# Attention mix with the probabilities as the stationary operand, and row maxima turned together with the queries

## The chip, the cores and the metric

One Trainium2 chip, all eight cores. Each core works on two sequences of the batch of 16 and exchanges nothing with the others. The metric is the device time in microseconds of the slowest core; the median of the runs is compared.

## What is computed

```
x = L0(x, cond)                      # RMS norm, gain and shift from a quantised projection of cond
h = ada_norm(x, cond)                # layer norm, then scale and shift from cond
q, k, v = heads(h @ wq + bq), heads(h @ wk + bk), heads(h @ wv + bv)     # 16 heads of 16
q, k = rotary(q), rotary(k)
scores = einsum('bhqd,bhkd->bhqk', q, k) / sqrt(16);  masked keys -> -inf
attn = softmax(scores);  out = einsum('bhqk,bhkd->bhqd', attn, v)
x = x + out @ wo + bo
h = ada_norm(x, cond)
x = x + gelu(h @ w1 + b1) @ w2 + b2  # 256 -> 1024 -> 256
```

x is 16 x 256 x 256 in float32. A core has 2 sequences (b) of 256 tokens, each in 2 tiles (t) of 128 tokens.

## The kernel before

The program is written by hand, engine by engine; what an engine does stands in the order of its block, and semaphores order the engines among each other. TensorE (PE) does all products, VectorE (DVE), ScalarE (ACT) and GpSimd (POOL) the rest. Large products are made of fp32r halves (hi and lo, three products); the softmax part uses plain f32 for the probabilities and values.

After the projections and the rotary step each head's queries and keys lie token-major in `tok`: 64 slots a head, four times 16, of which the first 16 are free for a row maximum (slot 0, `ROW_MAX`) and a mask term (slot 1, `ROW_MASK`), and the others hold the hi and lo parts. `stack` (L1034 on PE, L506 and L772 for the copies out of PSUM) turns two heads at a time into `stk`, features on partitions.

Attention runs over 8 groups G of four heads h (`GROUPS`, `HG`): 4 for each sequence. The loop on PE starts at `for G in range(1, GROUPS + 1)` and is skewed over several groups. For a group:

- `scores_for_max(G, h)` makes the scores with queries on partitions (`s1`), and DVE reduces them: `maxima(G, h)` (L782) writes the negated maximum of each query into a column of `nmax`.
- `maxima_t(G)` (L1079) turns `nmax` by two PE transposes into `mb[0]`, and ACT copies four rows of it, one for each head, into the maximum's row of `stk` (`put_maxima`, L527). Then the second product of the same queries and keys has the maximum subtracted already.
- `scores(G, h)` makes the scores again with keys on partitions (`s2`), and ACT takes the exponential into `prob` (`exp`, L520).
- `mix(G, t)` multiplies with the values, keys t. The stationary operand is `val`, 32 columns wide a head (16 values, a one for the row sum, 15 zeros), the moving operand 256 columns of `prob`; the four heads go to four strips of 32 partitions of `po`.
- `normalise(G)` on DVE: a 32 x 32 block transpose of `po` to `mixT` (L797, `mix_turned`, which frees `po` for the next group), the reciprocal of the sums (L801), the product into `mixN` (L807), and after every second group a transpose back into `on_raw` (L815). POOL splits that in hi and lo (`split_mix`, L346, L348); the last pack is split by DVE (`split_last_mix`, L824, L826).
- `project_out(b, t)` multiplies with `wo`: for sequence 0 in iterations 6 and 7 of the loop, for sequence 1 behind the second half of `ff1(0, ...)`.

After the loop PE has the last scores, the turned features of sequence 0 (`transpose_in`, L972), `mix` of group 6, the first two units of the hidden layer `ff1(0, i)`, `mix` of group 7, the other two, the output projection of sequence 1, and then the rest of the feed-forward layer of both sequences. Every product is recorded under the helper's line L954. `keep_warm(n)` puts n products of ones where nothing else is to be done.

Of the kernel before, what the change touches and what calls it, by code (L numbers as in the profile page):

```python
# [16 lines left out]
P = 128  # L17
# [30 lines left out]

MAX_ROW = [SLOT * (h % 2) + SLOT // 2 * (h // 2) for h in range(HG)]
# [33 lines left out]
def build(nc, x_in, cond, cond_t, mask, wproj_t, rows_early, rows_late, vecs, bias_row, rope, ident_in,  # L83
          wqkv_in, wo_in, ada1_in, ada2_in, w1_in, w2_in, out):
    with ExitStack() as ctx:
# [56 lines left out]
        rsum = sb("rsum", [P, 2, SEQ // VW])  # L142
# [54 lines left out]
        s2_done, exped, pv_done, mix_turned = sem("s2_done"), sem("exped"), sem("pv_done"), sem("mix_turned")  # L197
# [32 lines left out]
        WO_IN = {GROUPS - 2: range(NP - 1), GROUPS - 1: range(NP - 1, NP)}  # L230

        def score_bank(G, h):

            return (s1 if G == GROUPS - 1 and h < 2 else s2)[:, h % 2]

# [53 lines left out]
        def _(pool):  # L289
# [7 lines left out]
            gp.memset(nmax[:].bitcast(F32), 0.0).then_inc(zeroed, 1)  # L297
            gp.memset(tok[:, :, :, :, 0:HD].bitcast(F32), 0.0).then_inc(zeroed, 1)
            gp.memset(val[:, :, :, HD:VW], 0.0).then_inc(zeroed, 1)
            pool.wait_ge(zeroed, 9)  # L300
# [15 lines left out]
            def mask_rows(b):  # L316
                if b:

                    pool.wait_ge(tq_done, 8)
                for t in range(NT):  # L320
                    T = b * NT + t
                    gp.tensor_copy(tok[:, t, 1, :, ROW_MASK:ROW_MASK + 1],
                                   mask_b[:, T:T + 1].rearrange("p (o e) -> p o e", o=1).to_broadcast([P, NH, 1])).then_inc(slots_ready, 1)
# [39 lines left out]
            def upper_k():  # L363
# [4 lines left out]
                slots = tok[:, 0].rearrange("p a h (s e) -> p a h s e", e=HD)  # L368
                src = qk[:, 0].rearrange("p (a h o e) -> p a h o e", a=2, o=1, e=HD)[:, 1].to_broadcast([P, NH, 2, HD])
                gp.tensor_copy(slots[:, 1, :, UPPER_SLOTS[1], :], src).then_inc(hi_ready[1][1], 1)  # L370

            def lower(b, t, a):
# [3 lines left out]
                slots = tok[:, t].rearrange("p a h (s e) -> p a h s e", e=HD)  # L376
                src = qk[:, t].rearrange("p (a h e) -> p a h e", a=2, e=HD)[:, a]
                gp.tensor_tensor(slots[:, a, :, LOWER_SLOT[a], :], src, slots[:, a, :, 1, :].bitcast(F32),  # L378
# [38 lines left out]
            gp.memset(tok[:, :, 0, :, ROW_MASK:ROW_MASK + 1].bitcast(F32), 1.0).then_inc(slots_ready, 1)  # L417
            gp.memset(tok[:, :, 1, :, ROW_MAX:ROW_MAX + 1].bitcast(F32), 1.0).then_inc(slots_ready, 1)
# [19 lines left out]
            for i in range(2):  # L438
                lower_weight("1", i)
            split_mix(0)  # L440
            for i in range(2, W_QUARTERS):
                lower_weight("1", i)
            for p in range(1, NP):
                split_mix(p)
                if p == 1:
                    for i in range(2):
                        lower_weight("2", i)
            for i in range(2, W_QUARTERS):
                lower_weight("2", i)
# [10 lines left out]
        def _(act):  # L460
# [27 lines left out]
            def upper(b, t):  # L488

                if b == 0 and t == 0:  # L490
                    act.wait_ge(zeroed, 9)
                if b:

                    act.wait_ge(tq_done, 8)
                slots = tok[:, t].rearrange("p a h (s e) -> p a h s e", e=HD)
                src = qk[:, t].rearrange("p (a h o e) -> p a h o e", a=2, o=1, e=HD)
                for a in range(1 if b and t == 0 else 2):
                    act.wait_ge(summed[b][t][a], 1)
                    nc.scalar.copy(slots[:, a, :, UPPER_SLOTS[a], :], src[:, a].to_broadcast([P, NH, 2, HD])).then_inc(hi_ready[b][a], 1)  # L499
# [64 lines left out]
            for G in range(GROUPS):  # L564
# [5 lines left out]
                if G:  # L570
                    exp(G - 1, 2)
                    exp(G - 1, 3)
# [6 lines left out]
                exp(G, 1)  # L579
                stack(1, stacks[early:])  # L580
# [3 lines left out]
            exp(GROUPS - 1, 3)  # L584
            for b in range(NB):
# [14 lines left out]
        def _(dve):  # L600
# [128 lines left out]
            def lower_k(t):  # L729
                dve.wait_ge(hi_ready[0][1], t + 1)  # L730
                slots = tok[:, t].rearrange("p a h (s e) -> p a h s e", e=HD)
                src = qk[:, t].rearrange("p (a h e) -> p a h e", a=2, e=HD)
                v.tensor_tensor(slots[:, 1, :, 2, :], src[:, 1], slots[:, 1, :, 1, :].bitcast(F32),
# [18 lines left out]
            def values(b):  # L752
                dve.wait_ge(v_done, b + 1)
                if b == 0:
                    dve.wait_ge(zeroed, 9)
# [19 lines left out]
            def maxima(G, h):  # L775
                dve.wait_ge(s1_done, HG * G + h + 1)
                if G == 0:
                    dve.wait_ge(zeroed, 9)
                if G >= 2:
                    dve.wait_ge(mt_done, G - 1)  # L780
                c = MAX_ROW[h]
                v.tensor_reduce(nmax[:, G % 2, :, c:c + 1], s1[:, h % 2], AX.X, ALU.max, negate=True).then_inc(maxed, 1)  # L782

            def normalise(G):
# [3 lines left out]
                dims = slice(HD * side, HD * (side + 1))  # L788
                blocks = mixT[:, G % 2].rearrange("p (c e) -> p c e", e=VW)
                pack = mixN[:, p % 2].rearrange("p (c e) -> p c e", e=VW)  # L790
                recip = rsum[:, G % 2].rearrange("p (c o) -> p c o", o=1)

                def turn():
# [3 lines left out]
                    v.transpose(mixT[:, G % 2], po[:, 0]).then_inc(mix_turned, 1)  # L797

                def invert():
# [560 lines left out]
```

## Time and profile before

| | us |
|---|---|
| median of 3 runs | 117.53 (117.48 to 124.51) |
| the profiled execution | 117.29 |
| span of its slowest core (5) | 115.4 |
| spans of the eight cores | 113.4 to 115.4 |
| mean granted clock of the cores | 0.909 to 1.000 |
| PE busy, of the span | 99.5 (86%) |
| DVE, ACT, POOL busy | 81.6, 64.8, 48.7 |

The profile is of core 5, if no other core is named, and its times run from the start of the span. PE is the matmul part of TensorE and PEld its weight loads, which overlap with PE. A duration of a matmul in the records holds the time in the pipeline, so a row of several overlaps with the next; how fast a kind of work goes is read from one start to the next. The clock is TensorE's granted clock: 1.00 is 2.4 GHz and 0.50 is 1.2 GHz.

### The profile page before, as it was taken

How to read it: one execution, taken by the hardware profiler on the slowest of the kernel's cores; microseconds unless marked ns; L12 is line 12 of the kernel's file. 1: busy time of each engine (PE TensorE's matmuls, PEld its weight loads, DVE VectorE, ACT ScalarE, POOL GpSimd, SP SyncE). 2: the span in 40 equal slices, each digit the busy share in tenths (PEclk: the TensorE clock that was granted, in tenths of full speed). 3: DMA queues.
4: the chain of work that ended last, by engine and by line, in shares of the span. 5: the costliest groups of instructions: out<-in, count | busy, mean ns of one | idle time of the engine just before them, and what ended most of it. 6: DMA issues, size and time to landing. Idle time of an engine off the chain costs nothing.

```text
span 115.4 us, 2082 instructions; the slowest of 8 cores (113.4 to 115.4 us)
## 1 busy us (share of the span) xinstructions
PE 99.5 (86%) x718; PEld 78.2 (68%) x718; DVE 81.6 (71%) x200; ACT 64.8 (56%) x143; POOL 48.7 (42%) x73
## 2 busy tenths in 40 slices
PE   3849940399998999999999999999779999999990
PEld 3648930279677875668655766565439799999990
DVE  2909657884199997687978896969775496569711
ACT  4046052237036297788996986968987792335200
POOL 8544029822044354745992066099380037500000
PEclk9999975555899999999999999999999999999999
DMA  3789989610900000000000000000000000020011
GB/s 106 175 59 230 357 240 238 216 57 0 348 24 0 0 0 0 3 6 0 3 0 0 0 6 0 0 0 9 0 0 0 0 6 3 0 76 15 0 51 45
DMA packets 4931, 6.56 MB, mean 57 GB/s; under 512 B 948, under 2 KB 3510, under 8 KB 4920
## 3 DMA queue, kind: packets, MB, share of 16 engines
q1 hardware_dynamic: 4356, 6.33, 19.4%
q10 hardware_dynamic: 564, 0.08, 0.5%
q8 instruction: 6, 0.10, 0.3%
q14 instruction: 5, 0.04, 0.1%
HBM read 5.89 MB, written 0.52 MB: 56 GB/s over the span
## 4 chain that ended last, share of the span: by engine, by line
PE 67%; DMA 10%; DVE 7%; ACT 5%; issue 5%; POOL 3%; SPq 1%; ACTq 0%; POOLq 0%; DVEq 0%
PE s L954 29%; PE mb L954 18%; DMA prob<-in_wqkv 10%; PE po L954 9%; PE mb L1034 4%; PE s L1034 3%; PE mb L1079 2%; ACT prob L520 2%; DVE qk L727 1%; ACT stk L527 1%; DVE xh L704 1%; DVE rot L746 1%; POOL wqkv_lo L408 1%; DVE rot L748 1%; PE s L972 1%
## 5 line engine op out<-in xcount | busy, mean ns | idle before, releaser
L782 DVE TENSOR_REDUCE nmax<-s 128x2 fp32r<-128x512 f32 x32 | 21.2, 685 | 4.6 <-PE s L954 4.0
L954 PE MATMUL s<-stk 64*128 64x256 f32 x128 | 20.7, 317 | 1.3 <-ACT stk L527 0.6
L954 PEld LDWEIGHTS s<-stk 64*128 64x128 f32 x128 | 13.9, 185 | 9.7 <-issue 5.8
L520 ACT ACTIVATE prob<-s 128x512 f32<-128x512 f32 x32 | 17.6, 603 | 1.9 <-PE s L954 1.7
L527 ACT CAST stk<-mb 1x256 fp32r<-1x256 f32 x32 | 11.6, 364 | 4.4 <-PE mb L1079 4.1
L954 PE MATMUL mb<-w_hi,stk 128*128 128x256 f32 x64 | 11.8, 281 | 0.0
L954 PEld LDWEIGHTS mb<-w_hi,stk 128*128 128x128 f32 x64 | 10.0, 188 | 0.0
L593 ACT ACTIVATE prob<-s,vec 128x256 f32<-128x256 f32 x16 | 7.1, 471 | 5.0 <-PE s L954 5.0
L954 PE MATMUL po<-prob,val 128*32 128x256 f32 x128 | 9.8, 390 | 0.0
L954 PE MATMUL s<-ones_r 128*128 128x256 f32 x33 | 8.0, 419 | 2.0 <-POOL ones_r L292 2.0
L954 PE MATMUL s<-h_hi,w_hi 128*128 128x256 f32 x32 | 8.5, 288 | 0.8 <-ACT prob L520 0.8
L954 PE MATMUL mb<-w_lo,stk 128*128 128x256 f32 x32 | 8.9, 280 | 0.0
L954 PEld LDWEIGHTS s<-ones_r 128*128 128x128 f32 x33 | 7.4, 327 | 2.0 <-POOL ones_r L292 2.0
L954 PE MATMUL s<-h_hi,w_lo 128*128 128x256 f32 x32 | 8.3, 280 | 0.0
L499 ACT CAST tok<-qk 128x512 fp32r<-128x512 f32 x7 | 4.0, 616 | 5.6 <-POOL qk L361 5.4
L954 PEld LDWEIGHTS s<-h_hi,w_hi 128*128 128x128 f32 x32 | 6.0, 188 | 1.4 <-ACT prob L520 1.0
L972 PE MATMUL s<-ident,xh 128*128 128x128 f32 x4 | 1.1, 435 | 6.4 <-DVE xh L704 6.4
L954 PE MATMUL s<-h_lo,w_hi 128*128 128x256 f32 x32 | 6.6, 286 | 0.0
L378 POOL TENSOR_TENSOR tok<-qk,tok 128x256 fp32r<-128x256 f32 x6 | 4.5, 758 | 4.7 <-ACT tok L499 4.7
L704 DVE TENSOR_SCALAR xh<-X,mv,rstd 128x256 f32<-128x256 f32 x8 | 5.0, 661 | 2.0 <-POOL rstd L314 2.0
L346 POOL CAST on_hi<-on_raw 128x256 fp32r<-128x256 f32 x3 | 1.2, 396 | 11.8 <-DVE on_raw L815 11.8
L954 PEld LDWEIGHTS s<-h_hi,w_lo 128*128 128x128 f32 x32 | 6.1, 189 | 0.0
(176 smaller groups left out, 239.2 us busy)
## 6 DMA issues: line engine op xcount, KB each, us to landing
ada_both<-in_ada SPq DMA_DIRECT2D x2, 512.0 KB, 11.0
w_raw<-in_w SPq DMA_DIRECT2D x1, 1024.0 KB, 14.0
wp_both<-in_w SPq DMA_DIRECT2D x1, 1024.0 KB, 6.0
prob<-in_wqkv SPq DMA_DIRECT2D x1, 768.0 KB, 11.7
wp_both<-in_wproj_t SPq DMA_DIRECT2D x1, 512.0 KB, 3.7
X<-in_x SPq DMA_DIRECT2D x2, 256.0 KB, 9.2
rows<-in_rows_late SPq DMA_DIRECT2D x1, 384.0 KB, 11.4
prob<-in_wo SPq DMA_DIRECT2D x1, 256.0 KB, 11.5
```

The lines of the kernel that those rows point to most:

```text
L346: gp.tensor_copy(hi, on_raw[:, p % 2]).then_inc(on_upper, 1)
L378: gp.tensor_tensor(slots[:, a, :, LOWER_SLOT[a], :], src, slots[:, a, :, 1, :].bitcast(F32), ALU.subtract).then_inc(tok_k_ready[b] if a el ...
L499: nc.scalar.copy(slots[:, a, :, UPPER_SLOTS[a], :], src[:, a].to_broadcast([P, NH, 2, HD])).then_inc(hi_ready[b][a], 1)
L520: nc.scalar.activation(prob[:, G % 2, h], score_bank(G, h), ACT.Exp, scale=1.0 / float(np.sqrt(HD))).then_inc(exped, 1)
L527: a = nc.scalar.copy(stk[r:r + 1, 0, 2 * gr + h // 2, seq(b)], mb[0][c:c + 1, 0])
L593: nc.scalar.activation(g[:, m, seq(b)], F1_BANK[b][m // 2][:, m % 2 * SEQ:(m % 2 + 1) * SEQ], ACT.Gelu, bias=vec[:, V_F1 + m:V_F1 + m + 1] ...
L704: a = v.tensor_scalar(xh[:, T], X[:, T], mv[:, n, T, 0:1], rstd[:, n, T:T + 1], ALU.subtract, ALU.mult)
L782: v.tensor_reduce(nmax[:, G % 2, :, c:c + 1], s1[:, h % 2], AX.X, ALU.max, negate=True).then_inc(maxed, 1)
L954: return nc.tensor.matmul(o, lhs, rhs, start=start, stop=stop, skip_group_check=True)
L972: a = nc.tensor.transpose(dst[k][:, t * P:(t + 1) * P], src[:, b * NT + t, k * P:(k + 1) * P], ident[:])
L1034: ins = nc.tensor.transpose(STK_BANK[b][u][:, i * P:(i + 1) * P], tok[:, t, a, c:c + 2].rearrange("p h e -> p (h e)").bitcast(F32), ident[:])
L1079: a = nc.tensor.transpose(mb[0][:, 0, t * P:(t + 1) * P], nmax[:, G % 2, t, :].bitcast(F32), ident[:])
```

## The change

The products of probabilities and values are turned round, and so is what follows them:

- `mix(G, t)`: the stationary operand is a block of `prob`, 128 keys by 128 queries, the moving operand the 17 columns of the values (`val` loses its 15 zeros). Each head and each tile of queries is a product of its own, and the result (`mixed`, in `po`) has queries on partitions.
- `normalise(G)`: reciprocal and product straight from PSUM into `mix_n`; no transposes on DVE. `scaled_mix` frees `po`.
- `turn_mix(p)`, new on PE: after every second group two PE transposes of `mix_n` into a bank of `mb`, waited for by `keep_mix(p)`, new on ACT, which copies it to `on_raw` (p = 0, 1, 2), or by DVE's `split_last_mix`, which reads PSUM (p = 3).
- `maxima(G, h)` writes the negated maximum into slot 0 of the token-major queries. `maxima_t(G)` turns those queries a second time, four transposes, and `put_maxima(G)` copies all 128 partitions of the two pairs of heads over `stk` in one instruction. So the queries have their own `tok_q` for each sequence; the keys stay in `tok_k`.
- The order of `project_out` for sequence 0, of POOL's splits and of ACT's copies follows: the weights' lower halves come ahead of all splits on POOL.
- `nmax`, `mixT` and `mixN` and the zeroing of `nmax` and of the values' padding are gone.

```diff
-        tok = sb("tok", [P, NT, 2, NH, SLOT], F32R)
+        tok_q, tok_k = sb("tok_q", [P, NB, NT, NH, SLOT], F32R), sb("tok_k", [P, NT, NH, SLOT], F32R)
-        val = sb("val", [P, TT, NH, VW])
-        nmax = sb("nmax", [P, 2, NT, P], F32R)
+        val = sb("val", [P, TT, NH, HD + 1])
-        mixT = sb("mixT", [P, 2, SEQ])
-        mixN = sb("mixN", [P, 2, SEQ])
+        mix_n = sb("mix_n", [P, 2, NT, P])
...
+        TURN_BANK = [mb[2][:, 0], mb[2][:, 1], mb[0][:, 1], mb[0][:, 0]]
+        mixed = po[:, 0, 0:NT * HG * (HD + 1)].rearrange("p (t h e) -> p t h e", t=NT, h=HG)
...
+            def keep_mix(p):
+                act.wait_ge(on_turned, p + 1)
+                if p >= 2:
+                    act.wait_ge(on_split, p - 1)
+                nc.scalar.copy(on_raw[:, p % 2], TURN_BANK[p]).then_inc(on_ready, 1)
             def put_maxima(G):
                 b, gr = divmod(G, NG)
                 act.wait_ge(mt_done, G + 1)
-                for h in range(HG):
-                    r, c = SLOT * (h % 2) + ROW_MAX, MAX_ROW[h]
-                    a = nc.scalar.copy(stk[r:r + 1, 0, 2 * gr + h // 2, seq(b)], mb[0][c:c + 1, 0])
-                a.then_inc(max_added, 1)
+                nc.scalar.copy(stk[:, 0, 2 * gr:2 * gr + 2, seq(b)],
+                               flat(mb[0]).rearrange("p (i n) -> p i n", i=2)).then_inc(max_added, 1)
...
-                v.tensor_reduce(nmax[:, G % 2, :, c:c + 1], s1[:, h % 2], AX.X, ALU.max, negate=True).then_inc(maxed, 1)
+                v.tensor_reduce(tok_q[:, b, :, head, ROW_MAX:ROW_MAX + 1], s1[:, h % 2], AX.X, ALU.max, negate=True).then_inc(maxed, 1)
...
-                    v.transpose(mixT[:, G % 2], po[:, 0]).then_inc(mix_turned, 1)
-                    v.reciprocal(recip, blocks[:, :, HD:HD + 1]).then_inc(rsum_ready, 1)
+                    v.reciprocal(recip, mixed[:, :, :, HD:HD + 1]).then_inc(rsum_ready, 1)
...
-                    v.tensor_tensor(pack[:, :, dims], blocks[:, :, 0:HD], recip.to_broadcast([P, SEQ // VW, HD]),
-                                    ALU.mult).then_inc(scaled_mix, 1)
-                        v.transpose(on_raw[:, p % 2], mixN[:, p % 2]).then_inc(on_ready, 1)
+                    v.tensor_tensor(kept, mixed[:, :, :, 0:HD], recip.to_broadcast([P, NT, HG, HD]), ALU.mult).then_inc(scaled_mix, 1)
...
-                dve.wait_ge(on_ready, PACKS)
-                raw = on_raw[:, (PACKS - 1) % 2]
+                dve.wait_ge(on_turned, PACKS)
+                raw = TURN_BANK[PACKS - 1]
...
-                for t in range(NT):
-                    a = nc.tensor.transpose(mb[0][:, 0, t * P:(t + 1) * P], nmax[:, G % 2, t, :].bitcast(F32), ident[:])
+                b, gr = divmod(G, NG)
+                for i in range(2):
+                    for t in range(NT):
+                        c = HG * gr + 2 * i
+                        a = nc.tensor.transpose(mb[0][:, i, t * P:(t + 1) * P],
+                                                token_major(b, t, 0)[:, c:c + 2].rearrange("p h e -> p (h e)").bitcast(F32), ident[:])
...
                     if G >= 1:
-                        pe.wait_ge(mix_turned, G)
+                        pe.wait_ge(scaled_mix, G)
                 for j in range(HG):
-                    a = mm(po[VW * j:VW * (j + 1), 0, :], val[:, b * NT + t, gr * HG + j, :], prob[:, G % 2, j, t, :],
-                           t == 0, t == NT - 1)
+                    for to in range(NT):
+                        a = mm(mixed[:, to, j], prob[:, G % 2, j, t, to * P:(to + 1) * P], val[:, b * NT + t, gr * HG + j, :],
+                               t == 0 and j == 0 and to == 0, t == NT - 1)
...
+            def turn_mix(p):
+                pe.wait_ge(scaled_mix, SIDES * (p + 1))
+                if p:
+                    pe.wait_ge(on_ready, p)
+                for t in range(NT):
+                    a = nc.tensor.transpose(TURN_BANK[p][:, t * P:(t + 1) * P], mix_n[:, p % 2, t], ident[:])
+                a.then_inc(on_turned, 1)
```

PE in the loop, from the turned keys of one iteration to the maxima of the next (s1 are the scores for the maxima, s2 those for the exponentials, mb0 the turned maxima). A row counts the program's instructions; f32 products are two each in the trace. Before:

```order
L954 MATMUL s1<-stk 128x256 x2
L1034 MATMUL mb1<-ident,tok 128x128 x4
L954 MATMUL po<-prob,val 32x256 x4
L954 MATMUL s2<-stk 128x256 x4
L954 MATMUL s1<-stk 128x256 x2
L954 MATMUL po<-prob,val 32x256 x4
L954 MATMUL s1<-stk 128x256 x2
L1079 MATMUL mb0<-ident,nmax 128x128 x2
```

and after:

```order
L927 MATMUL s1<-stk 128x256 x2
L1007 MATMUL mb1<-ident,tok_k 128x128 x4
L927 MATMUL po<-val,prob 128x17 x8
L927 MATMUL s2<-stk 128x256 x4
L927 MATMUL s1<-stk 128x256 x2
L927 MATMUL po<-val,prob 128x17 x8
L927 MATMUL s1<-stk 128x256 x2
L1055 MATMUL mb0<-ident,tok_q 128x128 x4
```

Each call of the mix has eight products of 17 columns for four of 256, and the maxima come by four transposes of the queries for two of `nmax`; the rest stands as it stood.

PE ahead of the output projection of sequence 1 (`po<-wo_hi,on_hi`), behind the last hidden products of sequence 0. Before:

```order
L954 MATMUL s2<-h_hi,w1_lo 128x256
L954 MATMUL s2<-h_hi,w1_hi 128x256
L954 MATMUL s2<-h_hi,w1_lo 128x256
L954 MATMUL s2<-h_lo,w1_hi 128x256 x2
L954 MATMUL po<-wo_hi,on_hi 128x256
L954 MATMUL po<-wo_lo,on_hi 128x256
```

and after:

```order
L927 MATMUL s2<-h_hi,w1_lo 128x256
L927 MATMUL s2<-h_hi,w1_hi 128x256
L927 MATMUL s2<-h_hi,w1_lo 128x256
L927 MATMUL s2<-h_lo,w1_hi 128x256 x2
L1078 MATMUL mb0<-ident,mix_n 128x128 x2
L927 MATMUL po<-wo_hi,on_hi 128x256
L927 MATMUL po<-wo_lo,on_hi 128x256
```

Two transposes of the scaled mix (`mix_n`) now stand between the last hidden product and the output projection, which waits for the split of what they turn.

DVE in the fourth and fifth group, where it finishes the mix of earlier groups among the maxima (L782, later L785). Before:

```order
L797 STREAM_TRANSPOSE mixT<-po 128x256
L801 RECIPROCAL rsum<-mixT 128x8
L782 TENSOR_REDUCE nmax<-s1 128x2
L807 TENSOR_TENSOR mixN<-mixT,rsum 128x8x16
L782 TENSOR_REDUCE nmax<-s1 128x2 x3
L797 STREAM_TRANSPOSE mixT<-po 128x256
```

and after:

```order
L798 RECIPROCAL rsum<-po 128x8
L777 CAST stk<-mb1 128x4x128
L804 TENSOR_TENSOR mix_n<-po,rsum 128x8x16
L785 TENSOR_REDUCE tok_q<-s1 128x2 x2
L777 CAST stk<-mb2 128x4x128
L785 TENSOR_REDUCE tok_q<-s1 128x2 x2
L798 RECIPROCAL rsum<-po 128x8
```

The block transpose ahead of the reciprocal is gone, the product has moved up to it, and one copy of turned queries or keys (`stk<-mb1`) stands between the two.

## Rows read from the trace of the kernel before

**Rows 1.** The page: busy time of the engines, PE's clock in 40 slices

```profile
PE 99.5 (86%) x718; PEld 78.2 (68%) x718; DVE 81.6 (71%) x200; ACT 64.8 (56%) x143; POOL 48.7 (42%) x73
...
PEclk9999975555899999999999999999999999999999
```

**Rows 2.** Windows of core 5: stretch, length, busy time of each engine, clock, DMA share

```profile
61.64:66.19 4.55, 4.55 (x43) 2.98 (x44) 3.90 (x8) 4.01 (x9) 0.00 (x0) 1.00 0.00 0
...
80.30:86.60 6.30, 4.78 (x45) 2.54 (x44) 4.74 (x14) 5.66 (x14) 3.92 (x6) 1.00 0.01 3
```

**Rows 3.** Timeline of one and a half groups: start, duration, instructions, count, idle before

```profile
60.57 0.64 PE L954 MATMUL po<-prob,val 128*32 128x256 f32 x8
...
61.14 0.50 PE L954 MATMUL s<-stk 64*128 64x256 f32 x2
...
61.57 0.44 PE L1079 MATMUL mb<-ident,nmax 128*128 128x128 f32 x2
...
61.94 0.99 PE L954 MATMUL s<-stk 64*128 64x256 f32 x8
...
63.42 1.09 PE L1034 MATMUL mb<-ident,tok 128*128 128x128 f32 x8
...
64.44 0.75 PE L954 MATMUL s<-stk 64*128 64x256 f32 x6
64.53 0.59 ACT L506 CAST stk<-mb 128x512 fp32r<-128x512 f32 x1
...
68.85 1.38 PE L954 MATMUL s<-stk 64*128 64x256 f32 x6
```

**Rows 4.** The mix's matmuls (duration, first and last start), then timeline at the loop's end

```profile
L954 PE MATMUL po<-prob,val x128: 379/379/403, 55.5 to 90.5; 128*32 128x256 f32 x128
...
80.71 1.49 ACT L527 CAST stk<-mb 1x256 fp32r<-1x256 f32 x4 [0.27 <-PE mb L1079]
...
82.25 1.61 PE L954 MATMUL s<-stk 64*128 64x256 f32 x8 [0.57 <-ACT stk L527]
...
84.38 1.07 PE L954 MATMUL po<-prob,val 128*32 128x256 f32 x16
...
86.59 0.36 PE L954 MATMUL s<-h_hi,w_hi 128*128 128x256 f32 x1 [0.83 <-ACT prob L520]
```

**Rows 5.** The modulation's weight loads and matmuls: duration min/median/max, first and last start

```profile
L954 PEld LDWEIGHTS s<-condT,ada_both x16: 188/192/192, 13.6 to 15.3; 128*128 128x128 f32 x16
L954 PE MATMUL s<-condT,ada_both x16: 169/251/251, 13.7 to 15.3; 128*128 128x2 f32 x16
```

**Rows 6.** DVE's groups of the mix by form: count, busy us, mean ns

```profile
L797 DVE STREAM_TRANSPOSE mixT<-po 128x256 f32<-128x256 f32 x8 | 3.5, 442 | 3.4 <-PE po L954 3.4
...
L807 DVE TENSOR_TENSOR mixN<-mixT,rsum 128x128 f32<-128x128 f32 x8 | 2.5, 318 | 0.1
...
L801 DVE RECIPROCAL rsum<-mixT 128x8 f32<-128x8 f32 x8 | 1.6, 202 | 0.2
...
L826 DVE TENSOR_TENSOR on_lo<-on_raw,on_hi 128x256 fp32r<-128x256 f32 x1 | 0.4, 426 | 0.0
...
L824 DVE CAST on_hi<-on_raw 128x256 fp32r<-128x256 f32 x1 | 0.3, 293 | 0.0
```

**Rows 7.** Windows of core 5 around the first fall of the clock

```profile
13.60:15.50 1.90, 1.90 (x19) 1.90 (x17) 1.88 (x7) 0.00 (x0) 0.00 (x0) 1.00 1.05 357
15.50:16.00 0.50, 0.08 (x1) 0.00 (x0) 0.31 (x3) 0.41 (x1) 0.00 (x0) 1.00 0.85 213
16.00:17.00 1.00, 0.00 (x0) 0.00 (x0) 0.00 (x0) 1.00 (x2) 0.50 (x1) 0.50 0.69 164
```

**Rows 8.** Windows of core 0 at the loop's end, and its mix of group 6

```profile
79.00:82.30 3.30, 2.61 (x25) 1.43 (x22) 2.56 (x11) 2.97 (x8) 1.59 (x3) 1.00 0.02 5
82.30:85.70 3.40, 3.40 (x23) 1.57 (x22) 1.98 (x5) 2.52 (x6) 2.36 (x3) 0.50 0.00 0
...
83.69 1.94 PE L954 MATMUL po<-prob,val 128*32 128x256 f32 x16
```

More of the change, by code:

```diff
@@ L437, in _ @@
             add_row(1, R_BO, xh_ready, bo_added)
[L438 to L443, printed above, removed]
-                split_mix(p)
[L445 to L449, printed above, removed]
+            for n in "12":
+                for i in range(W_QUARTERS):
+                    lower_weight(n, i)
+            for p in range(NP):
+                split_mix(p)
             inverse_std(1, 0, mv2_ready, rstd2_s, rstd2_ready)
@@ L498, in upper @@
                     act.wait_ge(summed[b][t][a], 1)
-                    nc.scalar.copy(slots[:, a, :, UPPER_SLOTS[a], :], src[:, a].to_broadcast([P, NH, 2, HD])).then_inc(hi_ready[b][a], 1)
+                    if a and b:
+                        act.wait_ge(tq_done, 8)
+                    nc.scalar.copy(slots(b, t, a)[:, :, UPPER_SLOTS[a], :], src[:, a].to_broadcast([P, NH, 2, HD])).then_inc(hi_ready[b][a], 1)
             def stack(b, units):
@@ L571, in _ @@
                     exp(G - 1, 2)
+                if G == GROUPS - 2:
+                    keep_mix(1)
+                if G:
                     exp(G - 1, 3)
@@ L584, in _ @@
             exp(GROUPS - 1, 3)
+            keep_mix(PACKS - 2)
             for b in range(NB):
@@ L777, in maxima, with invert @@
                 if G == 0:
[L778 to L781, printed above, removed]
-                v.tensor_reduce(nmax[:, G % 2, :, c:c + 1], s1[:, h % 2], AX.X, ALU.max, negate=True).then_inc(maxed, 1)
+                    dve.wait_ge(zeroed, 8)
+                b, head = G // NG, G % NG * HG + h
+                v.tensor_reduce(tok_q[:, b, :, head, ROW_MAX:ROW_MAX + 1], s1[:, h % 2], AX.X, ALU.max, negate=True).then_inc(maxed, 1)
             def normalise(G):
                 p, side = divmod(G, SIDES)
[L788 to L793, printed above, removed]
+                kept = mix_n[:, p % 2].rearrange("p t (h s e) -> p t h s e", h=HG, s=SIDES)[:, :, :, side]
+                recip = rsum[:, G % 2].rearrange("p t (h o) -> p t h o", o=1)
+                def invert():
                     dve.wait_ge(pv_done, G + 1)
@@ L914, in _ @@
                 if G >= 3:
-                    turn()
+                    invert, scale = normalise(G - 3)
+                    invert()
                 stack(1, STACKED_IN.get(G, ())[1:])
                 if G >= 3:
-                    invert()
-                if G == GROUPS - 2:
-                    for finish in pending:
-                        finish()
-                    pending = ()
+                    scale()
             residual(0)
@@ L926, in _ @@
             norm_mean(1, 0, bn2_s, mv2_ready)
[L927 to L930 removed]
+            invert, scale = normalise(GROUPS - 3)
             invert()
+            scale()
             norm_apply(1, 0, rstd2_ready, xh2_ready)
[L933 to L934 removed]
             affine(0, 1)
@@ L1259, in _ @@
                     stack(1, stacks[:1])
-                if GROUPS - 2 <= G < GROUPS:
-                    project_out(0, 0, WO_IN[G])
+                if G == GROUPS - 2:
+                    turn_mix(0)
                 if G == GROUPS - 1:
-                    project_out(0, 1, WO_IN[G])
+                    project_out(0, 0, range(NP - 1, NP))
+                    project_out(0, 1)
                 if G % 2 == 0:
@@ L1280, in _ @@
                 if G == GROUPS - 2:
-                    project_out(0, 1, WO_IN[G])
+                    turn_mix(1)
+                    project_out(0, 0, range(NP - 1))
             scores(GROUPS - 1, 2)
@@ L1288, in _ @@
             keep_warm(WARM["hidden"], mb[0][:, 0])
+            turn_mix(PACKS - 2)
             for i in range(2):
@@ L1294, in _ @@
                 ff1(0, i, F1_BANK[0][i])
+            turn_mix(PACKS - 1)
             for t in range(NT):
```

70 lines of the change are left out of this document (24 added, 46 removed).

## The prediction

> **What bounds the kernel now.** I read the page first [rows 1]: TensorE (PE) is busy 86% of a 115.4 us span, and its clock row shows full speed from the eleventh slice on. VectorE (DVE) and ScalarE (ACT) are busy 71% and 56%. Then the attention loop by windows [rows 2]: one pass over a group of four heads, from 61.64 to 66.19, takes 4.55 us with PE busy for all of it, while DVE has 3.90 and ACT 4.01 us. So in the loop PE sets the pace with the two others close behind it; they make it wait only in places. Those that I count: in each of two groups six score matmuls take 1.38 us, not 0.75 [rows 3], and at the loop's end, 80.3 to 86.6, PE has 4.78 us of work in 6.30 [rows 2], held by four one-row copies of 1.49 us and by 0.83 us before the first hidden matmul; eight score matmuls there take 1.61 us [rows 4] against 0.99 elsewhere [rows 3]. A change that adds work to PE is therefore paid almost in full, and one that frees DVE or ACT is worth the waits just named. The profiled execution took 117.29 us, 1.9 more than its span and 0.2 under the median of 117.53; sums below are made on the span, and 1.9 is added at the end.
>
> **The new mix (PE).** Before, a call of mix(G, t) is four matmuls with a 32-column stationary block each, side by side in four column strips of the array; f32 makes each two instructions. The eight start at 60.57 and the next work starts at 61.14: 0.57 us a call [rows 3]. Its 128 instructions are 16 such calls; the last four are two pairs of 16 instructions, 1.07 us each with the drain [rows 4], of which I count 1.00. In all 12 x 0.57 + 2 x 1.00 = 8.8 us. After, a call is eight matmuls with a full 128 x 128 f32 block of probabilities as stationary operand and 17 moving columns, so 16 instructions, 256 in all, each with its own weight load and none side by side with another. The trace has the same shape once: the modulation matmuls, 128 x 128 f32 stationary with 2 moving columns. Sixteen loads start from 13.6 to 15.3 and sixteen matmuls from 13.7 to 15.3, 1.7/15 = 113 ns and 1.6/15 = 107 ns apart [rows 5]. Seventeen columns instead of 2 are small against that if they pass behind the next load. Bounds: 106 ns, just under the lower of the two, and 128 ns, from eight f32 transposes that take 1.02 us from their start to the next work's [rows 3] and stream 128 columns. I take 112, by the loads: 256 x 0.112 = 28.7 us, **+19.9** (+18.3 to +24.0). That a head's values are 17 columns and no longer 32 gives nothing back, since the load is what is paid.
>
> **Maxima (PE, ACT, DVE).** maxima_t turns the whole token-major queries, 4 transposes for 2, x8: 16 more transposes at 0.11 us, **+1.8** us on PE (eight take 1.09 us and two 0.44, so (1.09 - 0.44)/6 = 0.108; up to 1.02/8 = 0.128 [rows 3]). On ACT four copies of 1.49 us become one copy of 128 x 512, which the same engine does in 0.59 [rows 3, 4]: 0.9 us less a group, all beside PE work except at the loop's end. DVE's reduce writes elsewhere and costs the same.
>
> **Turning the mix back.** DVE drops eight transposes of 0.44 us [rows 6] and four of the same size in the other direction, about 5.3 us; none was what PE waited for in the middle of the loop, so nothing comes of it there. PE gains turn_mix: 4 x 2 transposes, 0.37 us a call from 61.57 to the next start at 61.94 [rows 3], **+1.5**. ACT gains three copies of 128 x 256, each less than the 0.59 of a copy twice that size, in place of the 0.9 that it is spared a group. The removed memsets on POOL stand before a wait for ScalarE's rounding and are worth nothing. Output projection of sequence 0 is moved, not changed.
>
> **Waits that go.** With PE some 2.7 us longer a group, DVE and ACT are ready in time: 2 x 0.63 for the six score matmuls, 6.30 - 4.78 = 1.5 at the end, and 1.61 - 0.99 = 0.6 inside the eight score matmuls there. The mix of group 6 now takes 3.6 us and covers the affine step and the rounding that the hidden matmuls wait for. Together **-3.4** (0 to -4.5).
>
> **Waits that come.** mix(G) now waits until DVE has scaled the group before from PSUM, reciprocal 0.20 and product 0.32, where it waited for a 0.44 transpose [rows 6]: the same within 0.2 us. Behind it in PE's queue stand the second score pair and the maxima of the next group. Once, in group 4, DVE's stack cast now stands between reciprocal and product, 0.4 us. At the end turn_mix(3) stands directly ahead of project_out(1, 0), which needs both halves of the split: the two transposes with their drain are 0.44, of which 0.37 is counted above, the cast 0.29 and the subtraction 0.43 [rows 3, 6], with four hand-offs of some 0.08 us, 1.1 us; before, 3.1 us of hidden matmuls lay over this. With 0.4 before the transposes of sequence 0's features: **+1.9**.
>
> Sum at full clock: 19.9 + 1.8 + 1.5 - 3.4 + 1.9 = +21.7, a span of 137.1 and a time of 139.0 us.
>
> **The clock.** TensorE's clock is not given with being busy. In 13.60 to 15.50 PE and its weight loads are busy 1.90 of 1.90 us, at full clock, and nearly all of it is that 2-column work; half a microsecond after its end, at 16.0, the granted clock is 0.50 (1.2 GHz), with PE idle for only 0.42 us [rows 7]. On core 0 the clock fell at 82.3, in a stretch of narrow score matmuls and mix in which PE was busy 2.61 of 3.30 us; in the 3.4 us after that it stood at half, and the 16 instructions of a mix took 1.94 us, not 1.07 [rows 8]. Core 5 passed the same place without a fall. So before the change the loop's end is already close to where the clock goes. After it, half of PE's time in each group (32 of the new instructions, 3.6 of about 7.3 us) is loads with 17 columns behind each. I expect the clock to fall within some microseconds of the first mix and to stay low until the hidden matmuls; that a few us of dense work bring it back is what core 0 shows, where it was at half for 3.4 us only. Everything on PE then takes twice as long, the waits for others less.
>
> The stretch from the first mix at 55.5 to the first hidden matmul at 86.6 is 31.1 us [rows 3, 4]. Of the +21.7 it gets 12 x (1.79 - 0.57) = 14.6, then 3.6 - 1.0 = 2.6 for group 6, six maxima 1.3, three turns 1.1, -3.4 and +0.8: 48.1 us at full clock. At half clock it is 96. Of this second 48.1 I take off 5 for the part run before the fall and 3 for hand-offs that don't stretch, and add 1.7 for 3.4 us of dense work at half clock until it is back: +41.8. The slowest of eight cores sets the time. Span 137.1 + 41.8 = 178.9, **time 181 us**. Its own range is 160 (the clock comes back for one or two stretches of transposes and scores) to 190 (it falls again in the mix of group 7, amid the hidden matmuls).
>
> **Rivals.** (1) The clock holds, because PE is never idle in the new loop; the windows of before speak for it as far as no fall stands in the body of the loop on core 5, the 13.6 to 16.0 stretch against it. 139 us (136 with the lower bound of the load and -4.5 for waits, 147 with the upper one and no wait removed). The Trainium skill ("TensorE: Matmul & The Clock Gate", Why this matters for your kernels) says that to keep the clock one avoids long gaps in which PE is idle. By that rule the new loop, without gaps, keeps its clock and this rival is the result; against it stand [rows 7], where the work before the fall had no gap. (2) The clock is lost for part of the loop only, rising in each stretch with many transposes and scores: the added time is a third to two thirds of 42, 153 to 167 us. (3) Not slower: the weight loads are pulled so far ahead that a 17-column pair costs much less than the load's own 112 ns. Outside the mix the change is worth 1.8 + 1.5 - 3.4 + 1.9 = +1.8, so with the 8.8 us of the old mix the new one would have to cost under (8.8 - 1.8 + 2.3)/256 = 36 ns an instruction to end within 2% of before, and 27 for no change at all. Sixteen such loads in a row at 112 speak against it: about 117 us. That the relief of ACT and DVE outweighs it has no ground in [rows 2], where PE is full.
>
> **How the numbers follow.** Clock lost for nearly the whole loop 0.62, 181 us; lost in part 0.14; holds 0.20, 139 us; not slower 0.04. The range goes from 136, inside the case that the clock holds, to 190. About 2% is what a measurement tells from no change; slower by more 0.96, within it 0.03, faster 0.01.
>
> **What would show it.** Right: 256 mix instructions with 128 x 128 loads about 112 ns apart where the clock is full and about 215 where it is half; PEclk at 5 from about 58 us until the hidden matmuls; ACT and DVE idle half of each group; a gap of about 1 us before the output projection of sequence 1. Wrong: PEclk at 9 through the loop (then 139), or loads much closer than 100 ns at full clock, or PE idle in the loop for DVE's product.

## The result, and the profile after

The changed kernel took 171.6 us (median of 4 runs, 170.81 to 171.83) against 117.98 for the kernel before on the same chip (4 runs, 117.48 to 124.51): 1.456 times as long, 95% interval 1.445 to 1.467. The ratio leaves out executions in a slower state that programs on all eight cores fall into at times, the one of 124.51 us among them. The forecast was 181.0 us, with 160 to 190 as the range of its own case.

The page of the changed kernel, here of core 7, the slowest, read as in [rows 1] (a group's row has its busy us and mean ns of one, then the engine's idle us before it and what ended them):

```profile
span 169.7 us, 2329 instructions; the slowest of 8 cores (164.4 to 169.7 us)
PE 156.5 (92%) x870; PEld 140.0 (83%) x870; DVE 76.4 (45%) x188; ACT 59.5 (35%) x122; POOL 47.3 (28%) x72
...
PE   5879189989999999999999999999999999799993
...
PEclk9999999999999995555555555555555585899999
...
L927 PEld LDWEIGHTS po<-val,prob 128*128 128x128 f32 x256 | 49.4, 297 | 2.2 <-issue 2.0
L927 PE MATMUL po<-val,prob 128*128 128x17 f32 x256 | 50.2, 347 | 0.1
L785 DVE TENSOR_REDUCE tok_q<-s 128x2 fp32r<-128x512 f32 x32 | 21.4, 688 | 23.4 <-PE s L927 23.2
```

Read the PE row and the PEclk row together. From the sixteenth slice to the 32nd TensorE is at 9 in its own row and at 5 in the clock's: it never stops working, and works at 1.2 GHz. VectorE's 32 maxima now have 23.4 us of idle time before them, nearly all of it (23.2) waiting for score matmuls. The mix has become the costliest group of the page.

The same by windows, core 7, the columns as in [rows 2]:

```profile
core 7: us, PE busy (x) PEld busy (x) DVE busy (x) ACT busy (x) POOL busy (x), PEclk, DMA share, GB/s
55.90:63.74 7.84, 7.78 (x68) 7.12 (x68) 4.78 (x9) 4.47 (x9) 7.84 (x8) 1.00 0.00 1
63.74:68.79 5.05, 5.05 (x26) 4.23 (x25) 1.10 (x2) 0.66 (x2) 5.05 (x5) 0.50 0.01 3
66.58:79.49 12.91, 12.91 (x61) 11.54 (x62) 3.77 (x7) 3.35 (x6) 2.42 (x2) 0.50 0.00 0
...
97.00:132.00 35.00, 34.88 (x165) 32.17 (x165) 8.76 (x27) 9.10 (x18) 3.13 (x6) 0.50 0.00 0
153.56:167.00 13.44, 13.44 (x112) 13.27 (x112) 8.02 (x22) 4.33 (x10) 1.29 (x1) 1.00 0.09 30
```

The first mix starts at 55.9. In the 7.84 us up to the fall at 63.74 PE is busy for 7.78, and the clock falls behind that, not behind a wait. The pass that was 4.55 us long in [rows 2], from one group's turned maxima to the next, is 12.91 us here (66.58 to 79.49). All eight cores lost the clock between 57.7 and 64.1 us. On seven of them it came back for 3.4 us, at 81.5 to 85.7, and went again, and on three of these (cores 0, 5 and 6) once more at 103 to 105 us. Core 0:

```profile
core 0: us, PE busy (x) PEld busy (x) DVE busy (x) ACT busy (x) POOL busy (x), PEclk, DMA share, GB/s
76.00:83.87 7.87, 7.87 (x39) 7.05 (x39) 3.01 (x5) 1.82 (x4) 0.00 (x0) 0.50 0.00 0
83.87:87.28 3.41, 3.36 (x32) 3.16 (x30) 1.19 (x3) 1.79 (x4) 0.00 (x0) 1.00 0.00 0
87.28:104.35 17.07, 17.07 (x83) 15.10 (x82) 3.87 (x7) 3.61 (x7) 1.12 (x2) 0.50 0.00 1
```

On the chain that ended last (start, duration, engine, tile and line; core 7) the end of the loop answers to [rows 4]:

```profile
118.68 3.54 PE po L927 x16
...
124.59 6.64 PE po L927 x32
...
132.06 4.39 PE s L927 x24
136.45 4.36 PE po L927 x32
140.82 5.17 PE s L927 x24
```

A call of 16 lasts 3.5 us, 220 ns an instruction, and a pair of calls 6.64, 208 ns each. The hidden matmuls of the kernel before, on the same chain of its core 5:

```profile
86.59 3.24 PE s L954 x24
...
90.83 3.07 PE s L954 x24
```

They take 4.39 and 5.17 us now, since the clock comes back only in the course of the first 24, at 135.4, goes again at 138.8 with the mix of group 7 and returns at 145.7. And in the timeline, ahead of the output projection of sequence 1:

```profile
145.81 0.38 PE L1078 MATMUL mb<-ident,mix_n 128*128 128x128 f32 x2
147.26 0.36 PE L927 MATMUL po<-wo_hi,on_hi 128*128 128x256 f32 x1 [1.07 <-DVE on_lo L815]
```

### The profile page after: what moved, and what is told of

It is laid out like the page before. It is cut to its first block, busy times and chain, and to the rows that moved or that the text cites. A ratio compares the mean times of both kernels' runs of the same rounds, so it can differ in the third digit from the quotient of the medians.

```text
span 169.7 us, 2329 instructions; the slowest of 8 cores (164.4 to 169.7 us)
## 1 busy us (share of the span) xinstructions
PE 156.5 (92%) x870; PEld 140.0 (83%) x870; DVE 76.4 (45%) x188; ACT 59.5 (35%) x122; POOL 47.3 (28%) x72
## 4 chain that ended last, share of the span: by engine, by line
PE 76%; DVE 8%; DMA 7%; POOL 3%; issue 2%; ACT 1%; SPq 1%; DVEq 0%; POOLq 0%
PE po L927 30%; PE s L927 23%; PE mb L927 11%; DMA prob<-in_wqkv 7%; PE mb L1055 4%; PE mb L1007 3%; PE s L1007 2%; DVE xh L709 2%; DVE stk L824 1%; PE mb L945 1%; DVE qk L732 1%; PE mb L1078 1%; POOL rstd L317 1%; DVE rot L751 1%; POOL wqkv_lo L410 1%
## 5 line engine op out<-in xcount | busy, mean ns | idle before, releaser
L927 PEld LDWEIGHTS po<-val,prob 128*128 128x128 f32 x256 | 49.4, 297 | 2.2 <-issue 2.0
L927 PE MATMUL po<-val,prob 128*128 128x17 f32 x256 | 50.2, 347 | 0.1
L785 DVE TENSOR_REDUCE tok_q<-s 128x2 fp32r<-128x512 f32 x32 | 21.4, 688 | 23.4 <-PE s L927 23.2
L927 PE MATMUL s<-stk 64*128 64x256 f32 x128 | 23.3, 403 | 0.2 <-DVE tok_q L785 0.2
L927 PEld LDWEIGHTS s<-stk 64*128 64x128 f32 x128 | 16.3, 260 | 5.4 <-issue 3.1
L526 ACT CAST stk<-mb 128x512 fp32r<-128x512 f32 x8 | 4.7, 586 | 24.2 <-PE mb L1055 24.2
L927 PE MATMUL s<-h_hi,w_hi 128*128 128x256 f32 x32 | 10.8, 348 | 0.0
L927 PE MATMUL s<-h_hi,w_lo 128*128 128x256 f32 x32 | 10.5, 341 | 0.0
L1055 PE MATMUL mb<-ident,tok_q 128*128 128x128 f32 x32 | 7.5, 376 | 0.0
L927 PEld LDWEIGHTS s<-h_lo,w_hi 128*128 128x128 f32 x32 | 6.5, 247 | 0.0
```

The source lines that it names most:

```text
L526: nc.scalar.copy(stk[:, 0, 2 * gr:2 * gr + 2, seq(b)], flat(mb[0]).rearrange("p (i n) -> p i n", i=2)).then_inc(max_added, 1)
L785: v.tensor_reduce(tok_q[:, b, :, head, ROW_MAX:ROW_MAX + 1], s1[:, h % 2], AX.X, ALU.max, negate=True).then_inc(maxed, 1)
L927: return nc.tensor.matmul(o, lhs, rhs, start=start, stop=stop, skip_group_check=True)
L1055: a = nc.tensor.transpose(mb[0][:, i, t * P:(t + 1) * P], token_major(b, t, 0)[:, c:c + 2].rearrange("p h e -> p (h e)").bitcast(F32), ide ...
```

## The experiments

The theory (A): the change costs twice. Each float32 block of probabilities costs the time of its load, whatever streams behind it; and with 17 columns behind each load TensorE, though never idle, loses its full clock. Twelve kernels were run. Each group was run on one chip with the kernel before beside it (117.4 to 117.7 us).

**More columns, the same instructions (e1, e2, e5).** The moving operand is widened by neighbouring heads' values, whose sums stand in columns that nobody reads; W is 2, 3 and, cut to 64 columns, 4.

```
-        mixed = po[:, 0, 0:NT * HG * (HD + 1)].rearrange(...)
+        mixed = flat(po)[:, 0:NT * HG * W * (HD + 1)].rearrange(...)
...
-                        a = mm(..., val[:, b * NT + t, gr * HG + j, :],
+                        a = mm(..., val[:, b * NT + t, gr * HG + j:gr * HG + j + W, :].rearrange("p h e -> p (h e)"),
```

51 columns:

> The changed kernel, with one edit: the moving operand of each of the 256 matmuls of the mix is 51 columns wide instead of 17 (the head's own 17 and those of the next two heads, whose sums nobody reads). Instructions, loads, waits and order stay as they are. Theory A (the change costs twice: the load of a 128x128 float32 block, about 107 ns at the full clock, sets the pace of the mix, and the clock falls because 17 columns behind each load keep TensorE's array nearly idle while its instructions follow without a gap): the clock stays at 1.00 from 58 us to the end, a mix call of 16 stays at 1.7 to 1.9 us, since 51 columns still end before the next load does, and the kernel takes 136 to 142 us. Rival B (the clock falls for what the loads themselves draw, or for the waits around the mix): the clock falls at 58 to 64 us as in the changed kernel and the time stays at 168 to 174 us. Rival C (the matmul, not the load, sets the pace): the pace grows with the columns, a call takes 3 us or more, and the time is over 160 us.

34 columns:

> The same edit at a smaller dose: 34 columns instead of 17 (the head's own and those of one neighbour, whose sums nobody reads). Theory A: the pace of the mix stays at 106 to 112 ns per instruction at the full clock; the clock stays at 1.00 for all or most of the loop; 136 to 150 us. Rival B: no difference from the changed kernel, 168 to 174 us. Rival C: a call of 16 takes over 2.3 us at the full clock.

64 columns:

> The moving operand of the mix at 64 columns (the head's own 17 and 47 of the next three heads, whose sums nobody reads), else as the run with 51 columns. There, cores that kept the clock had spans of 134 to 135 us, and a call of 16 lasted 1.72 to 1.96 us as with 17 columns; but at least one core in every execution lost the clock for a while. Theory A (two costs, loads at 107 ns and a clock that follows how many columns TensorE's array is given): with 64 columns all eight cores hold 1.00 in the loop, calls last 1.7 to 2.1 us, and the kernel takes 135 to 139 us in nearly every execution, with a spread of some 2 us instead of 27. Rival B2 (loads of 128x128 float32 back to back lower the clock by themselves, and columns only delay it): some cores fall below 0.95 again and the time is 142 us or more.

Measured: 34 columns 169.3 us (167.86 to 172.1); 51 columns 150.2 us, anywhere from 142.58 to 169.15; 64 columns 138.16 us (137.59 to 139.15), 1.174 times the kernel before (1.169 to 1.179). For 34 and 51 columns the spread of single cores says more than the medians. One execution of 51 columns, spans and mean clocks:

```profile
core 1: 137.2 us, clock 0.998
...
core 3: 148.4 us, clock 0.897
core 4: 133.4 us, clock 0.936
...
core 7: 147.3 us, clock 0.896
```

(Core 4's low mean is from 8.6 to 25.7 us, ahead of the loop.) In another execution seven cores ended after 133.9 to 138.8 us and one, at a mean clock of 0.784, after 167.4: one program, 28.6 us and more between that core and the others. With 64 columns the loop held 1.00 on seven cores and dipped on one, from 72.8 to 76.2. On core 3 of that run, which never lost the clock, the chain shows what the loads cost by themselves:

```profile
61.43 1.73 PE po L928 x16
...
63.88 1.97 PE po L928 x16
...
99.89 3.52 PE po L928 x32
103.80 2.89 PE s L928 x24
106.69 3.52 PE po L928 x32
```

Calls of 16 last 1.73 to 1.97 us with 64 columns as with 17 (1.89 and 1.69 in the changed kernel before its clock fell), 3.52/32 = 110 ns an instruction: the load sets the pace and the columns are free. That speaks against B (loads, or waits, lower the clock by themselves: the same loads at 64 columns keep it, but for one dip of 3.4 us; B2's 142 us was reached by no execution) and settles C (the matmul sets the pace). A's dose was wrong twice: I had 34 columns at 136 to 150 us, and the clock fell on all eight cores; I had 51 columns at 136 to 142 us with the clock at full, and it fell on four of the eight (cores 3, 5, 6 and 7) of the execution shown.

**The two parts of the change apart (e3, e4).** e3 is the kernel before with the diff's lines of mix, normalise, turn_mix, keep_mix and their orders; e4 the kernel before with tok_q and tok_k, the maxima in their slots, four transposes and one copy. (e4's values are stored 17 wide, to find room for tok_q, and its loads read 32 columns across two heads.)

> The kernel before with the mix part of the change alone (probabilities stationary, reciprocal and scale straight from the mix's bank, packs turned by TensorE, the orders that go with it); the maxima keep their old way over one transposed row per head and four narrow ScalarE copies. Theory A: nearly all of the loss is here, 168 to 175 us, clock falling at 57 to 65 us. Rival D (the turned maxima, with four transposes in place of two on the chain of every group, carry a real part of it): at most 160 us.

> The kernel before with the maxima part of the change alone (maxima written into the token-major queries, four transposes, one ScalarE copy of 128x512 in place of four of one row); the mix stays as it was, with 32 stationary columns of values. Theory A: within 2% of the kernel before, 116 to 120 us, with the clock at 1.00 in the loop: eight times some 0.25 us more of transposes against some 0.9 us less on ScalarE, of which little lay on the path. Rival D: over 120.5 us.

Measured: the mix part alone 168.6 us (166.09 to 169.25), the maxima part alone 117.00 us, 0.998 times the kernel before (0.993 to 1.003). Of the 53.6 us that the change costs, the mix part alone has 51.2 (168.6 against the 117.4 beside it); the maxima cost nothing that can be measured where the loop keeps its clock. What the other 2.4 us are isn't shown: the two were not measured beside each other, and the added transposes run at half clock in the changed kernel. D falls.

**The wait at the end (e6).** On the kernel with 64 columns:

```
-            for i in range(2, MF // 2):
-                ff1(0, i, F1_BANK[0][i])
-            turn_mix(PACKS - 1)
+            ff1(0, 2, F1_BANK[0][2])
+            turn_mix(PACKS - 1)
+            ff1(0, 3, F1_BANK[0][3])
```

> The kernel with 64 columns, with the turn of the last pack moved ahead of the last unit of hidden matmuls instead of behind it, so that the two VectorE steps that split the pack lie beside those 24 matmuls and not between the turn and the output projection. Theory A: the wait of 1.07 us in front of the output projection of sequence 1 goes, and with it 0.7 to 1.2 us of the time against the kernel with 64 columns. Rival E (something else is late at that point, so that the wait is only renamed): under 0.3 us.

Measured: 136.99 us against 138.16, 1.17 us less (1.162 times the kernel before, 1.157 to 1.166). The stall was worth its 1.07 us on the path.

**Half of the instructions (e7).** `for to in range(NT)` in mix becomes `for to in range(1)`, which leaves out the products of the second 128 queries.

> The changed kernel (17 columns), with the mix of the second 128 queries left out: 128 loads and 128 matmuls instead of 256; all that follows works on what stands in the bank for those queries, so half of the mixed values are not computed. Theory A: the pace stays at 106 to 112 ns per instruction at the full clock, so 128 fewer are worth 13.7 us of the 134 us span at the full clock (120 us); the calls that starve the array are half as long, so the clock is lost on some cores or on none, 122 to 150 us, and more than in proportion is won against 171.6. Rival F (half of the loss is the loads and half is fixed, whatever their number): 144 to 150 us with the clock falling at the first mix on every core as before.

Measured: 143.38 us (1.219, 1.211 to 1.227), 28.2 less than the changed kernel for 128 instructions. At full clock they are worth 128 x 0.11 = 14 us, so as much again came from the clock. My number held, my statement on the clock did not: it fell on all eight cores between 59.8 and 63.7, and was back for good at 107.6 to 112.3.

```profile
PEclk9999999999999999965555555555555699999999
...
L927 PEld LDWEIGHTS po<-val,prob 128*128 128x128 f32 x128 | 24.4, 286 | 2.1 <-issue 1.8
```

F's statement on the clock is the one that held, and its 144 to 150 us lay inside my own range and was missed by 0.6 us, so the time by itself doesn't part the two. What speaks against a fixed half is the sum: it would have given back the 14 us of the loads alone, and 28 came. What the low clock costs shrinks with the work that it stretches.

**The format of the block (e8).** Probabilities and values as bfloat16, in the changed kernel.

```
-        val = sb("val", [P, TT, NH, HD + 1])
+        val = sb("val", [P, TT, NH, HD + 1], BF16)
+        weights = prob[:].bitcast(BF16)[:, :, :, :, 0:SEQ]
```

(ScalarE's exponential writes, and mix reads, weights in place of prob.)

> The changed kernel with probabilities and values stored as bfloat16, so that each of the 256 loads and matmuls of the mix is of 128x128 bfloat16 in place of float32; the sums are of lower precision. Theory A (the price is the float32 block that is loaded for 17 columns): the pace falls to 60 ns or less, a call of 16 lasts under 1 us, the calls are then too short to cost the clock, and the kernel takes 116 to 126 us. Rival G (the pace is one of instructions, whatever the format): calls stay at 1.7 us and the clock falls, over 160 us.

Measured: 121.89 us (1.026, 1.020 to 1.033). By tile, core 0 (minimum, median and maximum ns; first and last start):

```profile
L930 PEld LDWEIGHTS po<-val,prob x128: 95/96/118, 53.2 to 88.3; 128*128 128x128 bf16 x128
L930 PE MATMUL po<-val,prob x128: 170/170/197, 53.2 to 88.3; 128*128 128x17 bf16 x128
```

256 records have become 128, since a float32 matmul is two instructions and a bfloat16 one is one, and eight take 0.19 to 0.34 us on the chain, at most 43 ns each where float32 had 110: a call falls from 1.9 to some 0.3 us. G falls. But the calls were not too short to cost the clock, as I had it: it was still lost once on every core, from between 72.8 and 78.5 us on, for 7 to 10 us, on core 0 behind two waits of PE for the turned packs, 0.33 us for ScalarE's copy and 0.77 for GpSimd's split.

**Does the kernel before profit from bfloat16? (e9, e10, e11)** e9 is the kernel before with e8's edit, e10 is e4 with it, e11 is e8 with 64 columns and the early turn of e6.

> The kernel before, with one edit: probabilities and values stored as bfloat16 (sums of lower precision); values stay the 32-column stationary operand and the probabilities the 256-column moving one. Theory A (the form of the mix decides: with 32 stationary columns a block of 32 is loaded for 256 moving columns, so little time goes into loads in either format): the mix shrinks from 8.8 us to 2 to 4 us, nothing is added to the chain of a group, and the kernel takes 110 to 116 us, faster than the changed form with bfloat16 (121.9). Rival H (the new form gains from having the maxima in slots and no 32x32 turns, once its loads are cheap): at 117 us or more this one is not faster than the kernel before, since ScalarE and VectorE then set the loop.

> The same edit on the kernel with the maxima part of the change alone, where ScalarE copies one 128x512 tile per group in place of four rows. Theory A: with the mix cheap, ScalarE is nearer to the path than in the kernel before, so its 0.9 us less per group show now: 1 to 3 us below the kernel before with bfloat16, 108 to 114 us. Rival H: the same time as that one within 0.5 us.

> The changed kernel with bfloat16 probabilities and values, 64 moving columns and the last turn ahead of the last hidden matmuls, the three edits together. With bfloat16 alone (121.9 us) every core lost the clock once, at 73 to 79 us, for 7 to 10 us. Theory A (of its 4.2 us over the kernel before, 3 to 5 are that loss, 1 the turn): 115 to 119 us if 64 columns keep the clock there. Rival I (the clock falls there because TensorE waits for the ScalarE copy and GpSimd's split of the turned packs, 1.1 us in a row before the output projection, which wider columns don't change): it falls at the same place, and the time is 119.5 to 121.5 us.

Measured: e9 118.98 us (1.008, 1.004 to 1.012), e10 117.19 us (0.995, 0.992 to 0.998), e11 118.71 us (1.008, 1.004 to 1.012). The expectation for e9 and e10 missed, by some 3 us each. H's number for e9 (117 or more) held, but its reason (ScalarE and VectorE set the loop) isn't what the windows of e9's core 4 show:

```profile
64.00:69.00 5.00, 4.63 (x38) 3.08 (x36) 4.46 (x11) 4.31 (x11) 3.58 (x4) 1.00 0.02 3
69.00:89.50 20.50, 19.59 (x102) 14.55 (x102) 12.89 (x36) 14.13 (x31) 9.30 (x11) 0.50 0.00 1
```

The mix became short and the clock went: on all eight cores within 60 to 92 us, for 17 us or more in all. PE spends 20.5 us at 1.2 GHz and is the bound there. What the shorter mix gave, the clock took. e10 lost it on all cores too, later and for 7 us, at 81 to 83 us. e11's time lies in A's range, but all its cores lost the clock, at 73 to 81 us for 3 to 14 us, at the place that rival I named: of the bfloat16 kernel's dip the edits cured a part only.

**Keeping the clock (e12).** In e10 the clock fell around two waits of PE; core 4, where it fell at 83.3:

```profile
82.03 0.66 PE L973 MATMUL mb<-ident,xh 128*128 128x128 f32 x4 [1.59 <-DVE xh L707]
...
84.28 0.55 PE L955 MATMUL s<-h_hi,w_hi 128*128 128x256 f32 x1 [0.95 <-ACT prob L525]
```

```
-WARM = {..., "hidden": 1}
+WARM = {..., "hidden": 7, "norm": 12}
...
             scores(GROUPS - 1, 3)
+            keep_warm(WARM["norm"], mb[0][:, 0])
             transpose_in(xh, 0, XT_BANK[1][0], xh2_ready, xt2_done)
```

> The kernel with the maxima part and bfloat16 (117.19 us), whose cores all lost the clock at 81 to 83 us for some 7 us, right behind a wait of 1.59 us of TensorE for the normalised rows of sequence 0 and ahead of one of 0.95 us for the affine. The edit fills both waits with matmuls of 256 columns whose sums nobody reads, 12 and 6 more of them (some 107 ns each at the full clock, 1.28 and 0.64 us), before the transposes of the normalised rows and before the first hidden matmuls. Theory A (the clock follows what TensorE's array is given; 6.8 us at half of it cost 3.4 us): the clock stays at 1.00 at 80 to 90 us and the kernel takes 113.0 to 115.0 us. Rival J (the clock is lost by then for the mix and the scores before the waits, or the waits are where it would have idled anyway): it falls all the same and the time is 116.5 to 118 us.

Measured: 115.17 us, 0.978 times the kernel before (0.971 to 0.984), 2.0 us less than e10, which was measured on another chip (each with the kernel before beside it, 117.60 and 117.74). In the profiled execution no core lost the clock in the loop or at its end, and on core 4 the same places read:

```profile
77.98 1.70 PE L955 MATMUL mb<-ones_r 128*128 128x256 f32 x12
79.64 0.65 PE L973 MATMUL mb<-ident,xh 128*128 128x128 f32 x4
80.23 0.40 PE L955 MATMUL po<-prob,val 128*32 128x256 bf16 x8
80.56 1.09 PE L955 MATMUL mb<-ones_r 128*128 128x256 f32 x7
81.91 0.36 PE L955 MATMUL s<-h_hi,w_hi 128*128 128x256 f32 x1 [0.26 <-ACT prob L525]
...
83.25 0.72 PE L955 MATMUL s<-h_lo,w_hi 128*128 128x256 f32 x2 [0.63 <-DVE h_lo L724]
```

The first wait is gone and the second is 0.26 us, but a third, for the lower halves of the hidden matmuls' input, has grown from 0.14 to 0.63 us. J falls; the time came out 0.17 us above the range that I gave. Of the kernels here this one is the fastest, 1.6 to 2.9% below the kernel before; e10 is 0.2 to 0.8% below it. It keeps the maxima part of the change, rejects its mix, and pays with probabilities and values of bfloat16 precision. The same filling in float32 wasn't tried.

## Why the prediction was right, and by how much its terms were off

- **The load sets the price of the mix** (112 ns, bounds 106 to 128). Right, and the same at 17 and at 64 columns: 110 ns an instruction in a pair of calls at full clock, 108 to 123 in single calls (1.73 to 1.97 us). By e5's chain twelve calls of 1.91 and two pairs of 3.52 are 30.0 us, 117 ns an instruction, where the prediction had 28.7; against the 8.8 of before +21.2 for +19.9.
- **All else at full clock** (+1.8, +1.5, -3.4, +1.9, together +1.8). e5 stands 20.5 us above the kernel before, so all else is -0.7: 2.5 less than I had. The maxima are part of it: e4, which has their four transposes and the relief on ScalarE that goes with them, is -0.4 us (its interval reaches 0.3 above nothing), with no longer mix that could have hidden a wait. The sum was +21.7, a time of 139.0; e5 has 138.2. That the sum came out within 1 us is luck in part: the two errors went against each other.
- **The waits that come.** The large one was as forecast: 1.07 us for 1.1 ahead of project_out(1, 0), worth 1.17 in e6. Ahead of the transposes of sequence 0's features PE is idle for 0.60 us in e5, where the prediction had 0.4, and for 0.12 in the changed kernel at half clock. Two more, on no list of mine, stand in e5 at full clock (core 3): 0.41 us for ScalarE's exponentials and 0.27 for GpSimd's split of a pack.
- **The clock falls within some microseconds of the first mix and stays low until the hidden matmuls.** It fell on all eight cores, at 57.7 to 64.1 us. It stayed low all the way on core 7 alone, the slowest; on the others it came back for 3.4 us once or twice, which the prediction had as the lower end of its case. One reading behind it was off by a slice, without effect: the page of before has an 8 in the eleventh slice of its clock row and full speed from the twelfth. Rival 1 (it holds without gaps) fell. By the Trainium skill ("TensorE: Matmul & The Clock Gate", Why this matters for your kernels) the way to keep the clock is to leave no long gaps between matmuls; this case's trace doesn't agree that this is enough, with PE busy 7.78 of the 7.84 us ahead of the fall. With e12 it agrees in direction: two waits, of 1.59 and 0.95 us, were filled and the clock stayed.
- **The price of the clock (+41.8) is the term that was mis-sized**: 171.6 - 138.2 = 33.4. The step is "the stretch at half clock is twice the stretch at full". From the first mix to the first hidden matmul e5's core 3 takes 103.80 - 56.78 = 47.0 us (I had 48.1), the changed kernel 132.06 - 55.9 = 76.2, not the 48.1 + 48.1 - 5 - 3 = 88.2 of the prediction. Of the 47.0 some 7.8 lie before the fall; the other 39.2 became 68.3, 1.74 times, where I had twice less 3 us. No piece doubles in full: a pair of calls of the mix goes from 3.52 to 6.64 (1.89), a call from 1.93 to 3.52 (1.82), six score matmuls from 0.67 to 1.15 (1.7); and of PE's waits in the stretch, 1.37 us in e5, 0.18 is left. What in each piece doesn't stretch no run shows. Behind the stretch the hidden matmuls add 4.39 + 5.17 - 2.89 - 2.92 = 3.8 us, where I had 1.7, because the mix of group 7 costs the clock once more; the prediction had that as the upper end of its case, and it happened inside a smaller total.

So the prediction had the mechanism, and its size of the clock's cost was 8 us too high. ACT and DVE were idle for more than the half of each group that it named: DVE is busy for 3.77 of the 12.91 us of the pass above.

Open: what in a stretch decides the fall. The runs show that more moving columns behind the same loads keep the clock and that filled waits keep it; that e9 lost it because a shorter mix leaves the score matmuls, on 64 of the 128 rows, as most of the loop is argued and wasn't tried apart.

## What to carry to other kernels

Which operand stays is decided by the load: here a 128x128 float32 block cost two loads of 110 ns for 17 columns each, where a 32-column block served 256 columns, so put the wide operand on the moving side, or make the block bfloat16. Then read PEclk next to PE before believing any busy share, and for every edit that makes TensorE's work narrower or shorter ask whether the clock survives it: this one lost 20 us to loads and 33 to the clock, and a cut that should have won several microseconds won none. Where TensorE waits near such a place, matmuls that nobody reads in that wait can be the cheapest microseconds in the kernel.

## What the hardware did that I had not expected

- Between 34 and 64 columns behind a load lies the whole difference: 169.3, 150.2 and 138.2 us for 34, 51 and 64. At 51 the clock of single cores differs in one execution, and the time from run to run by 27 us.
- A bfloat16 block is loaded and used in some 40 ns, a float32 one in 2 x 110: over five times. By the Trainium skill ("TensorE: Matmul & The Clock Gate", Weight-path perf modes — Fast Weight Load (FWL) and DoubleRow) a full block that isn't float32 has a faster way in, about twice; the trace agrees in direction and shows 110/40, some 2.7, for one instruction.
- Storing the mix's operands as bfloat16 in the kernel before halved its instructions, cost the clock on all eight cores for 17 us or more, and made the kernel 0.8% slower.
